# A graph kernel that takes part of its destination rows in pairs from a table of next rows, with ScalarE laying them beside the source rows

## The chip, the cores and the metric

One core of one Trainium2 chip runs the program. The metric is the device time of one execution in microseconds, median of several runs.

## The reference, cut to what matters

```
x = (50000, 64) float32; src, dst = 50000 edges, sorted by dst; three layers:
    xi = x[dst];  xj = x[src]
    m = concatenate([xi, xj - xi])                        # 128 wide
    h = relu(m @ w1 + b1) @ w2 + b2                       # 128 -> 256 -> 64
    x = segment_sum(h, dst) / max(count(dst), 1)          # relu between layers
out = layernorm(x_in + x)
```

Every layer needs, for each edge, the row of its destination and that of its source. Since `dst` is sorted, edges of one destination stand together (a run). `dst` is drawn as 50000·u², so runs are long for small node numbers and there are many nodes without any edge.

## The kernel before

Edges are cut into NG = 98 groups of 512 (128 partitions by T = 4). GpSimd issues every gather: one indirect DMA fetches one row for each partition, so a half of a group takes four. There are four buffers (SLOTS), `rows0` to `rows3`, each with a near half (destination row) and a far half (source row).

The program runs in five stages, and on GpSimd, which issues in program order, they follow each other:

1. Destination pass: 98 x 4 gathers of `x[dst]` (L434, `rows<-x_in,idx`). SyncE writes each group out to the table `xi_rows` (L338) and loads the next index tile.
2. Meanwhile the other engines count the edges of each node. VectorE and ScalarE build one-hot rows (L771, L775, L627), TensorE adds them up, and the counts give each node its place in the list of runs. ScalarE then builds `node_table`, which holds each node's 64 values and two place words, in 98 tiles `xt` (L638 load, L656 fill, L660 store), and loads `same_run` (L648, L650). GpSimd waits for the table after its destination pass.
3. Layer 0: 98 x 4 gathers from `node_table` (L434). The near half comes back from `xi_rows` by a plain load on SyncE (L350). TensorE transposes both halves (L537), multiplies (L595, L563) and transposes sums back (L576). ScalarE copies and applies relu (L677, L685, L701), and VectorE keeps places (L851, L852) and runs the sums (L887). SyncE loads index and near half of a group once the group four before it is transposed.
4. Layers 1 and 2: 98 x 4 gathers each, from the table of the layer before.
5. Norm: 98 x 2 gathers of paired rows (L451), with a table twice as wide.

`pick_pair` (L841) is a constant that layer 2 needs. A new layer's first gather waits until the last rows of the one before are stored.

Of the kernel before, what the change touches and what calls it, by code (L numbers as in the profile page):

```python
# [44 lines left out]
P = 128  # L45
N = 50000
# [16 lines left out]
XT_SLOTS = 7  # L63
XT_ROUNDS = NG // XT_SLOTS
CHUNK = R // XT_ROUNDS
# [3 lines left out]
OH_ROUNDS = NG * T // OH  # L69


def uses(k):

    return -(-(NG - k) // SLOTS)

# [6 lines left out]
def program(nc, x, src, dst, dst_next, dst_prev, dst_line, dst_line_back, w1, b1, w2, b2, out):  # L82
    ctx = ExitStack()
    with ctx:
# [18 lines left out]

        def by_group(table):
            return table[0:R, :].rearrange("(g p t) d -> g p (t d)", p=P, t=T)

# [19 lines left out]
        same_run = sb("same_run", [P, R], U8)  # L126
# [5 lines left out]
        pick_pair = sb("pick_pair", [NG, NG + 2, D], BF16)  # L132
        hi_i = sb("hi_i", [P, NG * T], I32)
        lo_i = sb("lo_i", [P, NG * T], I32)
        hi = sb("hi", [P, NG * T])
        lo = sb("lo", [P, NG * T])
        oh_hi = sb("oh_hi", [P, 2, OH // 2, NG], BF16)
# [16 lines left out]
        place_t = sb("place_t", [P, 2, NG, T])  # L154
# [3 lines left out]
        xt = [sb(f"xt{k}", [P, T, W]) for k in range(XT_SLOTS)]  # L158
        idx = [sb(f"idx{k}", [P, T], I32) for k in range(SLOTS)]
        rows = [sb(f"rows{k}", [P, T, PITCH]) for k in range(SLOTS)]  # L160
        flat = [r[:, :, :].rearrange("p t w -> p (t w)") for r in rows]
        feat = [sb(f"feat{k}", [P, G]) for k in range(2)]
        hidden = [sb(f"hidden{k}", [P, HH, G]) for k in range(2)]

        value = [sb(f"value{k}", [P, G]) for k in range(2)]
        sums = [sb(f"sums{k}", [P, G + 1]) for k in range(2)]
# [19 lines left out]
                    (mask_ps[0][:, :], mask_ps[1][:, :], feat_ps[0][:, :], feat_ps[1][:, :])]  # L186
# [22 lines left out]
        place_made = sem("place_made")  # L209
        facts_made = sem("facts_made")  # L210
        xt_loaded = sems("xt_loaded", XT_SLOTS)
        xt_filled = sem("xt_filled")
        xt_stored = sems("xt_stored", XT_SLOTS)
# [54 lines left out]
        def over_groups(eng, step, lag=0, first=1, size=SLOTS):  # L268


            for i in range(first):
                for k in range(size):
                    step(i, k)
            with eng.Fori(first, NG // size) as i:  # L274
                for k in range(size):
                    step(i, k)
            for n in range(NG // size * size, NG + lag):
                step(n // size, n % size)

# [37 lines left out]
        def _(sp):  # L317
# [7 lines left out]
            sp.wait_ge(edges_in, 48)  # L325

            def first(i, k):
                n = i * SLOTS + k
                if exists(n) and not (isinstance(i, int) and i == 0):
                    wait(sp, xi_stored[k], 16 * i)  # L330
                    sp.dma_start(idx[k][:, :], dst_row[:, cols(n)]).then_inc(idx_loaded[k], 16)
                if exists(n - 2):
                    s = slot_of(k, 2)
                    sp.wait_ge(gathered[s], 16 * T * (slot_uses(i, k, 2) + 1))
                    if isinstance(n, int) and n - 2 + SLOTS >= NG:

                        sp.dma_start(idx[s][:, :], src_i[:, cols(s)]).then_inc(idx_loaded[s], 16)
                    sp.dma_start(by_group(xi_rows)[bass.ds(n - 2, 1), :, :].rearrange("a p (t d) -> p (a t) d", t=T),  # L338
                                 rows[s][:, :, xi_part(0)]).then_inc(xi_stored[s], 16)

            over_groups(sp, first, lag=2)
            for l in range(L):
# [6 lines left out]
                def load_near(i, k):  # L349
                    sp.dma_start(rows[k][:, :, xi_part(l)],  # L350
# [4 lines left out]
                if l == 0:  # L355
                    for k in range(SLOTS):
                        sp.wait_ge(xi_stored[k], 16 * uses(k))
# [10 lines left out]
                def load(i, k):  # L368
# [7 lines left out]
                    load_near(i, k)  # L376

                over_groups(sp, load)
# [31 lines left out]
        def _(pool):  # L410
# [6 lines left out]
            pool.iota(iota_hi[:, :], [[1, NG]], base=0, channel_multiplier=0, allow_small_or_imprecise_dtypes=True)  # L417
            pool.drain().then_inc(constants, 1)
# [7 lines left out]
            def gather(table, turn, ready, places):  # L426


                def step(i, k):
                    if isinstance(i, int) and i == 0:  # L430
                        ready(k)
                    wait_alone(pool, idx_loaded[k], 16 * (turn * uses(k) + i + 1))
                    for t in range(T):
                        pool.indirect_dma_start(  # L434
                            out=places(k, t), out_offset=None, in_=table,
                            in_offset=bass.IndirectOffsetOnAxis(ap=idx[k][:, t:t + 1], axis=0)).then_inc(gathered[k], 16)
                over_groups(pool, step)

            def gather_pairs(table):

                def step(i, k):
                    n = i * 2 * SLOTS + k
                    s, at = k % SLOTS, k % 2 * 2
                    if isinstance(n, int) and n == 0:
                        edges_ready(L - 1)(0)
                    if k % 2 == 0:
                        wait_alone(pool, idx_loaded[k // 2], 16 * ((L + 1) * uses(k // 2) + i + 1))
# [8 lines left out]
            def nothing(k):  # L456
                pass

            def nodes_ready(k):
                if k == 0:  # L460
                    for j in range(XT_SLOTS):
                        pool.wait_ge(xt_stored[j], 16 * XT_ROUNDS)

            def edges_ready(l):

                def ready(k):
                    if k == 0:
                        pool.wait_ge(zero_row_in, 16 * L)
                        for j in range(SLOTS):
                            pool.wait_ge(made_stored[j], 16 * uses(j) * (l + 1))  # L470
                            if l == L - 1:
                                pool.wait_ge(behind_stored[j], 16 * behind_uses(j))
                return ready

            def near_half(k, t):
                return rows[k][:, t, 0:D]

            def far_half(l):
                return lambda k, t: rows[k][:, t, xj_part(l)]

            def far_half_and_places(k, t):
                return rows[k][:, t, D:D + W]

            gather(x, 0, nothing, near_half)
            gather(node_table, 1, nodes_ready, far_half_and_places)
            gather(edge_rows[0], 2, edges_ready(0), far_half(1))
            gather(edge_rows[1], 3, edges_ready(1), far_half(2))
# [4 lines left out]
        def _(pe):  # L492
# [20 lines left out]
            for a, steps in enumerate((4, 5, 11, 11)):  # L513
                pe.wait_ge(upto_step, steps)
                for t in range(T):
                    last = pe.transpose(facts_ps[a][:, t, :], facts[:, a, t:G:T], ident[0:NG, 0:NG])
                last.then_inc(facts_turned, 1)

# [4 lines left out]
            pe.wait_ge(pairs_picked, 1)  # L523
            for l in range(L):
                at = l * NG

                def stages(i, k):
                    n = i * SLOTS + k
                    if exists(n):

                        pe.wait_ge(gathered[k], 16 * T * ((l + 1) * uses(k) + i + 1))
# [472 lines left out]
```

## Time and profile before

| | us |
|---|---|
| median of 3 runs (2276.99 to 2278.34) | 2278.16 |
| the profiled execution, its own time | 2277.2 |
| its span, first to last instruction | 2275.3 |
| GpSimd busy | 1678.5 |
| TensorE busy | 1384.9 |
| ScalarE busy | 1272.0 |
| VectorE busy | 1220.6 |

The time of an execution is 1.9 us more than its span. Busy time leaves out the issuing of DMAs by SyncE and ScalarE, and on GpSimd it leaves out a part of each gather that shows as idle time put down to "issue". The row of each gather has a start, a duration and that idle time ahead of it.

### The profile page before, as it was taken

Reading aid. Unit: us, or ns where it says so; the run is one execution under the profiler, and the core shown is the slowest. Engines: PE = TensorE matmul, PEld = TensorE weight load, DVE = VectorE, ACT = ScalarE, POOL = GpSimd, SP = SyncE. Lnnn points to the kernel's source line nnn. Section 1 sums busy time; section 2 is a strip of 40 time slices with the busy share of each in tenths; the row PEclk is TensorE's granted clock in tenths of the full one; section 3 lists DMA queues with packets and bytes.
Section 4 is the critical chain, followed back from the end, with each engine's and each line's share of the span. In section 5 each row is a group of like instructions: output and inputs, shape, how many; then the busy total and the mean of one; then the engine's idle time right before and its main releaser. Section 6 shows DMA issues by size and latency. Waiting matters only on the chain.

```text
span 2275.3 us, 38392 instructions
## 1 busy us (share of the span) xinstructions
PE 1384.9 (61%) x6593; PEld 715.9 (31%) x6593; DVE 1220.6 (54%) x3085; ACT 1272.0 (56%) x2845; POOL 1678.5 (74%) x1778
## 2 busy tenths in 40 slices
PE   6840000008888888868888888868888888820000
PEld 2310000004444444434444444434444444410000
DVE  8970000004444444436666666656666666658877
ACT  7941100005655555545555555546666667668888
POOL 7777777777777777757777777757777777747776
PEclk9975555559999999989999999989999999965555
DMA  3269972233344334424444434435555555545555
GB/s 79 52 143 230 232 177 55 52 62 77 80 81 80 80 79 81 81 59 81 78 80 80 80 79 78 79 61 105 104 107 105 105 106 105 105 106 156 154 153 141
DMA packets 557275, 229.02 MB, mean 101 GB/s; under 512 B 463037, under 2 KB 527042, under 8 KB 557254
## 3 DMA queue, kind: packets, MB, share of 16 engines
q0 software_dynamic: 56448, 64.74, 18.4%
q1 hardware_dynamic: 298496, 78.63, 15.3%
q10 hardware_dynamic: 202310, 85.43, 14.2%
q14 instruction: 15, 0.12, 0.0%
q8 instruction: 6, 0.10, 0.0%
HBM read 137.27 MB, written 90.42 MB: 100 GB/s over the span
## 4 chain that ended last, share of the span: by engine, by line
POOL 50%; issue 30%; DMA 13%; DVE 3%; PE 2%; SPq 1%; POOLq 1%; DVEq 0%; ACT 0%; ACTq 0%
POOL rows L434 48%; DMA rows<-edge_rows,idx 8%; DMA idx<-start_of 2%; POOL rows L451 2%; DMA rows<-x_in,idx 1%; DMA idx<-dst_row 1%; DVE hidden L933 1%; PE feat_ps L537 1%; DVE hidden L953 1%; PE hidden_ps L595 1%; PE value_ps L563 1%; POOLq L274 0%; PE back_ps L576 0%; DVEq L933 0%; SPq L338 0%
## 5 line engine op out<-in xcount | busy, mean ns | idle before, releaser
L434 POOL DMA_INDIRECT rows<-edge_rows,idx x784 | 739.7, 944 | 267.5 <-issue 227.1
L595 PE MATMUL hidden_ps<-feat,w_sb 128*128 128x512 f32 x1176 | 587.9, 623 | 14.3 <-DVE feat L859 7.6
L537 PE MATMUL feat_ps<-ident,rows 128*128 128x128 f32 x1176 | 192.8, 287 | 554.7 <-DMA rows<-xi_rows 352.3
L434 POOL DMA_INDIRECT rows<-x_in,idx x392 | 375.5, 958 | 120.3 <-issue 115.2
L434 POOL DMA_INDIRECT rows<-node_table,idx x392 | 369.9, 944 | 119.5 <-issue 119.5
L685 ACT ACTIVATE value<-value_ps,b_sb 64x256 f32<-64x256 f32 x588 | 276.8, 471 | 297.9 <-PE value_ps L563 283.8
L701 ACT ACTIVATE hidden<-hidden_ps,b_sb 128x512 f32<-128x512 f32 x588 | 395.6, 687 | 58.5 <-PE hidden_ps L595 43.0
L677 ACT ACTIVATE feat<-feat_ps 64x512 f32<-64x512 f32 (+1 forms) x294 | 174.5, 594 | 420.9 <-PE feat_ps L537 392.6
L537 PEld LDWEIGHTS feat_ps<-ident,rows 128*128 128x128 f32 x1176 | 126.5, 142 | 790.1 <-issue 564.1
L859 DVE TENSOR_TENSOR_SCAN feat<-same_run,feat,feat_ps 64x512 f32<-64x512 f32 (+1 forms) x194 | 248.0, 1278 | 141.5 <-PE feat_ps L537 137.9
L563 PE MATMUL value_ps<-hidden,w_sb 128*64 128x256 f32 x2352 | 319.6, 392 | 0.4 <-ACT hidden L701 0.4
L887 DVE TENSOR_TENSOR_SCAN sums<-mask_ps,sums,value 65x512 f32<-65x512 f32 x194 | 248.0, 1278 | 106.9 <-ACT value L685 103.5
L595 PEld LDWEIGHTS hidden_ps<-feat,w_sb 128*128 128x128 f32 x1176 | 200.6, 190 | 276.2 <-issue 270.5
L451 POOL DMA_INDIRECT rows<-edge_rows,idx x196 | 190.7, 973 | 79.4 <-issue 62.9
L851 DVE COPY end_of<-rows 128x4 int32 (+1 forms) x98 | 17.4, 177 | 379.2 <-DMA rows<-node_table,idx 378.6
L903 DVE TENSOR_TENSOR_SCAN sums<-mask_ps,sums,value 128x512 f32<-128x512 f32 x98 | 125.9, 1284 | 131.9 <-ACT value L685 131.7
L576 PEld LDWEIGHTS back_ps<-ident,sums 65*128 65x128 f32 (+1 forms) x1180 | 178.0, 207 | 22.0 <-issue 13.3
L576 PE MATMUL back_ps<-ident,sums 65*128 65x65 f32 (+1 forms) x1180 | 179.4, 274 | 8.6 <-DVE sums L887 4.4
L563 PEld LDWEIGHTS value_ps<-hidden,w_sb 128*64 128x64 f32 x2352 | 142.6, 136 | 71.9 <-issue 3.7
L730 ACT ACTIVATE sq<-hidden,neg_mean 128x64 f32<-128x64 f32 x392 | 136.3, 348 | 14.5
L933 DVE SCALAR_TENSOR_TENSOR hidden<-rows,own_scale 128x64 f32<-128x64 f32 x392 | 95.0, 282 | 62.3 <-DMA rows<-edge_rows,idx 62.0
L627 ACT ACTIVATE made_all<-iota_lo,lo_offset 128x512 bf16<-128x512 int16 x196 | 122.3, 711 | 1.1 <-PE hidden_ps L504 1.0
(92 smaller groups left out, 1109.5 us busy)
## 6 DMA issues: line engine op xcount, KB each, us to landing
edge_rows<-made_all ACTq DMA_DIRECT2D x392, 128.0 KB
rows<-edge_rows SPq DMA_DIRECT2D x196, 128.0 KB, 2.8
rows<-edge_rows,idx POOLq DMA_INDIRECT x980
node_table<-xt ACTq DMA_DIRECT2D x98, 132.0 KB
xi_rows<-rows SPq DMA_DIRECT2D x98, 128.0 KB, 2.4
xt<-x_in ACTq DMA_DIRECT2D x98, 128.0 KB, 2.9
rows<-xi_rows SPq DMA_DIRECT2D x98, 128.0 KB, 2.5
rows<-x_in SPq DMA_DIRECT2D x98, 128.0 KB, 2.1
```

What stands on the lines that cost most here:

```text
L434: pool.indirect_dma_start(out=places(k, t), out_offset=None, in_=table, in_offset=bass.IndirectOffsetOnAxis(ap=idx[k][:, t:t + 1], axis=0) ...
L451: pool.indirect_dma_start(out=flat[s][:, a * 2 * D:(a + 1) * 2 * D], out_offset=None, in_=table, in_offset=bass.IndirectOffsetOnAxis(ap=id ...
L537: last = pe.transpose(feat_ps[k % 2][:, t:G:T], rows[k][:, t, 0:2 * D], ident[:, :])
L563: last = pe.matmul(value_ps[e * D:(e + 1) * D, :], w2_sb[:, l, h, :], hidden[b][:, h, e * G // 2:(e + 1) * G // 2], start=(h == 0), stop=( ...
L576: last = pe.transpose(back_ps[:, t, 0:wide], sums[k % 2][0:wide, 1 + t:G + 1:T], ident[0:wide, 0:wide])
L595: pe.matmul(hidden_ps[:, h, :], w1_sb[:, l, h * P:(h + 1) * P], feat[b][:, :], start=True, stop=True).then_inc(hidden_made, 1)
L677: act.activation(feat[k % 2][by_copy, :], feat_ps[k % 2][by_copy, :], ACT.Copy)\
L685: last = act.activation(value[b][0:D, e * G // 2:(e + 1) * G // 2], value_ps[e * D:(e + 1) * D, :], ACT.Identity, bias=b2_sb[e * D:(e + 1) ...
L701: act.activation(hidden[b][:, h, :], hidden_ps[:, h, :], ACT.Relu, bias=b1_sb[:, l * HH + h:l * HH + h + 1]).then_inc(hidden_kept, 1)
L730: act.activation(sq[:, :], res[k][:, t, :], ACT.Square, bias=neg_mean[:, t:t + 1], accum_out=var[k][:, 0, t:t + 1]).then_inc(squared, 1)
L859: dve.tensor_tensor_scan(along(l, feat[k % 2][xi_part(l), :]), same_run[xi_part(l), bass.ds(n * G, G)], along(l, feat_ps[k % 2][xi_part(l) ...
L887: dve.tensor_tensor_scan(along(l, sums[b][0:D + 1, 1:G + 1]), mask_ps[b][0:D + 1, :], along(l, value[b][0:D + 1, :]), carry, ALU.mult, ALU ...
```

## The change

- The destination pass ends after EARLY = 36 groups. The first 36 groups of layer 0 take their near half from `xi_rows` as before.
- For groups 36 to 97 of layer 0, two more gathers a group fetch 128 words each from a new table `next_rows`, at `dst * 64` words: the row of a node and the row that follows it in the table. `next_rows` holds in row i the values of node i if it has an edge, else those of the next node that has one. So of two neighbouring edges the second's row is either the first's own or the next in the table. ScalarE copies both rows into the near half (L873), one group ahead, and VectorE overwrites the second with the first's where both edges have the same destination (L1062, COPY_PREDICATED).
- `next_rows` is made during layer 0's first 28 groups, two rows of each of 7 segments a partition at a time: SyncE loads x and a mask (L458, L459), VectorE runs two COPY_PREDICATED of 128x7x64 (L1049), SyncE stores (L464). Seven more gathers fetch the first row after each segment (L642). GpSimd waits for the whole table before group 36.
- `node_table` is made otherwise. x is loaded into one large tile `arena` in 7 pieces while the one-hot rows are built (L803). The places go to DRAM and come back in a layout by partition (L815, L817); 7 fills and 7 stores of 128 x 14,784 bytes follow (L821, L824). `same_run` and the buffers `feat`, `hidden`, `value`, `sums` share `arena`'s memory afterwards; `same_run` is loaded at group 35 of layer 0 by 4 DMAs, and `pick_pair` is made at the start of layer 1.
- Layers 1, 2 and the norm are as before.

```diff
-            gather(x, 0, nothing, near_half)
-            gather(node_table, 1, nodes_ready, far_half_and_places)
-            gather(edge_rows[0], 2, edges_ready(0), far_half(1))
-            gather(edge_rows[1], 3, edges_ready(1), far_half(2))
+            over_groups(pool, gather_destinations, count=EARLY)
+            pool.wait_ge(after_made, 1)
+            for j in range(SEGS):
+                pool.indirect_dma_start(out=after_rows[:, j, :], out_offset=None, in_=x, ...
+            for l in range(L):
+                gather_layer(l)
...
+                    if late:                                    # GpSimd, gather_layer
+                        wait_alone(pool, pair_idx_loaded[k], 16 * (i - early_uses() + 1))
+                        for a in range(T // 2):
+                            pool.indirect_dma_start(
+                                out=paired_rows[k][:, 2 * a:2 * a + 2, :]..., in_=row_and_next,
+                                in_offset=bass.IndirectOffsetOnAxis(ap=pair_idx[k][:, 2 * a:2 * a + 1], axis=0))\
+                                .then_inc(paired[k], 16)
+                    wait_alone(pool, idx_loaded[k], 16 * (gathers_before(l, k) + i + 1))
+                    gather(k, table, far_half(l, k))
+                    if l == 0 and isinstance(n, int) and n == EARLY - 1:
+                        for j in range(SLOTS):
+                            pool.wait_ge(ahead_stored[j], 16 * sum(1 for c in range(NEXT_CHUNKS) if c % SLOTS == j))
...
+                        if late:                                # TensorE
+                            pe.wait_ge(chosen, n - EARLY + 1)
...
+                    if l == 0 and exists(n + 1) and (late or ...):    # ScalarE, behind the relus of group n
+                        act.wait_ge(paired[s_next], 16 * (T // 2) * (use + 1))
+                        act.activation(near_half(0, s_next), paired_rows[s_next][:, :, :], ACT.Copy).then_inc(copied, 1)
...
+                    if late and exists(n):                      # VectorE, at the head of group n
+                        wait_alone(dve, copied, n - EARLY + 1)
+                        wait_alone(dve, pair_same_loaded[k], 16 * (i - early_uses() + 1))
+                        dve.copy_predicated(near_half(0, k)[:, 1:T:2, :], pair_same[k][:, 1:T:2]...,
+                                            paired_rows[k][:, 0:T:2, :]).then_inc(chosen, 1)
...
+                    if l == 0 and late is False:                # SyncE, behind index and near half of group n
+                        c = n - SLOTS
+                            wait_alone(sp, ahead_made, c + 1)
+                            store_ahead(c, k)
+                        c, s, u = n - 1, slot_of(k, 1), slot_uses(i, k, 1)
+                                wait_alone(sp, ahead_stored[s], 16 * u)
+                            load_ahead(c, s)
```

On GpSimd, from the end of the destination pass into layer 0, the program before has these rows (a row is an instruction or a run of equal ones; the loop rows are ISA, REGISTER_ALU and branches):

```order
L434 DMA rows<-x_in,idx 128x64 x8
L434 DMA rows<-node_table,idx 128x66 x16
L274 UNCONDITIONAL_BRANCH
L274 ISA
L434 DMA rows<-node_table,idx 128x66 x8
L258 ISA
L434 DMA rows<-node_table,idx 128x66 x8
L274 REGISTER_ALU
L274 COMPARE_AND_BRANCH
```

After the change, from layer 0's first loop to the head of the loop over its groups from 36 on:

```order
L579 DMA rows<-node_table,idx 128x66 x16
L347 REGISTER_ALU
L347 COMPARE_AND_BRANCH
L579 DMA rows<-node_table,idx 128x66 x48
L367 UNCONDITIONAL_BRANCH
L367 ISA
L602 DMA paired_rows<-next_rows,pair_idx 128x128 x2
L331 ISA
L579 DMA rows<-node_table,idx 128x66 x4
L602 DMA paired_rows<-next_rows,pair_idx 128x128 x2
L579 DMA rows<-node_table,idx 128x66 x4
```

A late group has six gathers where it had four, and its two pair gathers stand ahead of its four source gathers.

On ScalarE, one group inside layer 0's late loop, after the change (before, the row L873 and its ISA are not there):

```order
L842 REGISTER_ALU
L844 ACTIVATE arena<-feat_ps 128x512
L852 ACTIVATE arena<-value_ps,b_sb 64x256 x2
L867 ISA
L868 ACTIVATE arena<-hidden_ps,b_sb 128x512
L867 REGISTER_ALU
L868 ACTIVATE arena<-hidden_ps,b_sb 128x512
L873 ACTIVATE rows<-paired_rows 128x4x64
L877 ISA
L877 DMA edge_rows<-made_all 128x256
```

The copy of the next group's paired rows stands behind this group's two relus (L868) and ahead of the store of finished rows.

On SyncE, one group in layer 0's first loop, after the change (before, only the rows of index and near half, as L347 and L350):

```order
L475 ISA
L475 DMA idx<-src_i 128x4
L478 ISA
L478 DMA rows<-xi_rows 128x4x64
L464 REGISTER_ALU
L464 ISA
L464 DMA next_rows<-early 896x1x128
L331 ISA
L458 REGISTER_ALU
L458 ISA
L458 DMA ahead_skip<-skipped 128x7x2
L459 DMA early<-x_in 128x7x128
```

Three more DMAs stand behind each group's two, in the same queue.

## Rows read from the trace of the kernel before

**Rows 1.** The page: busy us (share of the span) and number of instructions.

```profile
PE 1384.9 (61%) x6593; PEld 715.9 (31%) x6593; DVE 1220.6 (54%) x3085; ACT 1272.0 (56%) x2845; POOL 1678.5 (74%) x1778
```

**Rows 2.** The chain of work that ended last, shares of the span.

```profile
POOL 50%; issue 30%; DMA 13%; DVE 3%; PE 2%; SPq 1%; POOLq 1%; DVEq 0%; ACT 0%; ACTq 0%
```

**Rows 3.** Groups on GpSimd: busy us, mean ns, idle before.

```profile
L434 POOL DMA_INDIRECT rows<-x_in,idx x392 | 375.5, 958 | 120.3 <-issue 115.2 <-DMA idx<-dst_row 4.0 <-DVE idx L744 1.1
L434 POOL DMA_INDIRECT rows<-node_table,idx x392 | 369.9, 944 | 119.5 <-issue 119.5
L451 POOL DMA_INDIRECT rows<-edge_rows,idx x196 | 190.7, 973 | 79.4 <-issue 62.9 <-DVE hidden L953 16.2 <-DMA idx<-pair_row 0.3
```

**Rows 4.** Timeline around layer 0's two ends: start us, us, engine.

```profile
499.58 0.94 POOL L434 DMA_INDIRECT rows<-node_table,idx  x1 [0.30 <-issue]
...
987.67 0.95 POOL L434 DMA_INDIRECT rows<-node_table,idx  x1 [0.30 <-issue]
...
990.37 0.66 PE L537 MATMUL feat_ps<-ident,rows 128*128 128x128 f32 x4 [0.95 <-DMA rows<-node_table,idx]
...
1002.99 0.94 POOL L434 DMA_INDIRECT rows<-edge_rows,idx  x1 [14.37 <-DMA edge_rows<-made_all]
```

**Rows 5.** Timeline of the counting stage and the constant behind it.

```profile
136.31 0.61 ACTq L638 DMA_DIRECT2D xt<-x_in  x1
...
136.67 0.70 ACT L627 ACTIVATE made_all<-iota_lo,lo_offset 128x512 bf16<-128x512 int16 x1
...
142.54 1.29 DVE L800 SCALAR_TENSOR_TENSOR facts<-upto,has 98x512 f32<-98x512 f32 x2
...
157.96 3.48 DVE L841 COPY pick_pair<-pick 98x6400 bf16<-98x6400 bf16 x1
...
157.73 4.52 POOL L434 DMA_INDIRECT rows<-x_in,idx  x1 [0.30 <-issue]
```

**Rows 6.** All queues in 150 to 152.5 us.

```profile
DMA packets 1387, 0.83 MB, mean 334 GB/s; under 512 B 763, under 2 KB 1346, under 8 KB 1386
```

**Rows 7.** Windows: us, busy (x) by engine, PEclk, DMA share, GB/s.

```profile
200.00:320.00 120.00, 0.00 (x0) 0.00 (x0) 0.00 (x0) 14.12 (x67) 90.73 (x97) 0.50 0.95 232
330.00:490.00 160.00, 0.00 (x0) 0.00 (x0) 0.00 (x0) 0.00 (x0) 120.99 (x129) 0.50 0.28 53
520.00:980.00 460.00, 388.38 (x1933) 209.59 (x1932) 215.42 (x553) 268.61 (x462) 347.74 (x369) 1.00 0.40 80
```

**Rows 8.** Queue q10 in layer 2, queue q1 in the norm: packets, MB, share.

```profile
q10 hardware_dynamic: 99757, 24.78, 24.3%
...
q1 hardware_dynamic: 30816, 22.64, 34.1%
```

**Rows 9.** Timeline of one group of layer 0.

```profile
975.21 0.66 PE L537 MATMUL feat_ps<-ident,rows 128*128 128x128 f32 x4 [0.75 <-DMA rows<-node_table,idx]
...
977.45 1.98 PE L595 MATMUL hidden_ps<-feat,w_sb 128*128 128x512 f32 x4
...
979.48 0.69 ACT L701 ACTIVATE hidden<-hidden_ps,b_sb 128x512 f32<-128x512 f32 x1 [0.17 <-PE hidden_ps L595]
```

**Rows 10.** Windows of 1 us at layer 1's end, columns as in rows 7.

```profile
1501.00:1502.00 1.00, 0.00 (x0) 0.00 (x0) 1.00 (x2) 0.00 (x0) 0.00 (x0) 1.00 0.00 0
1502.00:1503.00 1.00, 0.41 (x4) 0.44 (x4) 0.45 (x1) 0.00 (x0) 0.00 (x0) 0.83 0.39 131
```

**Rows 11.** Timeline of TensorE at layer 0's first groups.

```profile
506.52 1.08 PE L537 MATMUL feat_ps<-ident,rows 128*128 128x128 f32 x4 [352.34 <-DMA rows<-xi_rows]
508.29 3.78 PE L595 MATMUL hidden_ps<-feat,w_sb 128*128 128x512 f32 x4 [0.69 <-ACT feat L677]
...
514.08 1.98 PE L595 MATMUL hidden_ps<-feat,w_sb 128*128 128x512 f32 x4
```

**Rows 12.** Groups on VectorE: busy us, mean ns.

```profile
L771 DVE TENSOR_TENSOR oh_hi<-iota_hi,hi 128x392 bf16<-128x392 f32 x98 | 55.6, 567 | 8.0 <-PE hidden_ps L504 6.4
...
L960 DVE TENSOR_TENSOR made_all<-hidden,var 128x256 f32<-128x256 f32 x98 | 41.3, 422 | 0.1
```

More of the change, by code:

```diff
@@ L69, with early_uses @@
 OH_ROUNDS = NG * T // OH
+SHARE = (OH_ROUNDS - 1) // PIECES
 def uses(k):
     return -(-(NG - k) // SLOTS)
+def early_uses():
+    return EARLY // SLOTS
 def behind_uses(k):
@@ L367, in _, with load @@
                     load_near(0, k)
-                def load(i, k):
+                def load(i, k, late):
                     if isinstance(i, int) and i == 0:
@@ L424, in _, with gather @@
                                base=-NG, pattern=[[1, NG + 2]], channel_multiplier=1).then_inc(constants, 1)
[L426 to L437, printed above, removed]
+            def gather(k, table, places):
+                for t in range(T):
+                    pool.indirect_dma_start(
+                        out=places[:, t, :], out_offset=None, in_=table,
+                        in_offset=bass.IndirectOffsetOnAxis(ap=idx[k][:, t:t + 1], axis=0)).then_inc(gathered[k], 16)
@@ L664, in _ @@
-            table(0)
-            with act.Fori(1, XT_ROUNDS) as i:
-                table(i)
+            for a in range(PIECES):
+                load_nodes(a)
+                with act.Fori(1 + a * SHARE, 1 + (a + 1) * SHARE) as i:
+                    signs(i)
+            for i in range(1 + PIECES * SHARE, OH_ROUNDS):
+                signs(i)
+            act.wait_ge(place_made, 1)
+            act.dma_start(place_rows.rearrange("a (h c) -> h a c", c=G), place_of_rows[:, :, :]).then_inc(place_stored, 16)
@@ L668, in _, with stages @@
+            act.wait_ge(node_stored, 16 * PIECES)
             for l in range(L):
                 at = l * NG
-                def stages(i, k):
+                def stages(i, k, late):
                     n = i * SLOTS + k
+                    if l == 0 and isinstance(n, int) and n == EARLY - 1:
+                        act.wait_ge(line_stored, 32)
+                        for c in range(2):
+                            for a in range(2):
+                                act.dma_start(same_run[xi_part(a), c * R // 2:(c + 1) * R // 2],
+                                              goes_on[a:a + 1, c * R // 2:(c + 1) * R // 2].broadcast_to([D, R // 2]))\
+                                    .then_inc(runs_in, 16)
```

377 lines of the change are left out of this document (265 added, 112 removed).

## The prediction

> **What bounds the kernel now.** I read the page first. Busy shares mislead here: TensorE 61%, GpSimd 74%, nobody near full [rows 1]. The chain that ended last says more: GpSimd 50% and "issue" 30%, so four fifths of the span is one engine's own sequence [rows 2]. The groups on GpSimd explain it: a gather is busy 0.944 to 0.973 us, and 119.5 us of idle for 392 gathers (0.305 each) is put down to issue [rows 3]. A gather thus costs 1.25 us of GpSimd, a group of four 4.99 us, and no other engine ended that idle time in layer 0. Layer 0 confirms it: first gather at 499.58, last at 987.67 plus 0.95, so 489.0 us for 392, or 1.248 each [rows 4]. In it TensorE is busy 388 of 460 us and waits for gathers; VectorE has 215, ScalarE 269 [rows 7]. What counts is the number of gathers, and whether GpSimd ever waits.
>
> **What the change does to the sum.** I sum against the profiled execution's own time, 2277.2; its span is 1.9 less, and the median of the runs is 1 more.
>
> 1. *Gathers.* The destination pass took 392. Now it takes 36 x 4 = 144, plus 7 for the rows after the segments, plus 62 x 2 = 124 pair gathers: 275, so 117 fewer, x 1.248 = **-146.0**. A pair gather is 512 bytes wide a partition, as those of the norm, 0.973 against 0.944 [rows 3]: 124 x 0.03 = **+3.7**. A late group is then 4 x 1.248 + 2 x 1.277 = 7.55 us.
>
> 2. *The constant.* One gather took 4.52 us, while VectorE's 3.48 us copy for `pick_pair` ran [rows 5]. It moves into the gap ahead of layer 1, where GpSimd idles 14.37 us [rows 4]: **-3.6** here, and I add **+1** there, as the copy ends near the first gather (0 to 3.6).
>
> 3. *Start of layer 0.* GpSimd's own work would reach layer 0 at 3.8 (499.58 less the pass's 375.5 + 120.3 [rows 3, 4]) + 151 x 1.248 = 192, plus some 3 us for gathers that are longer than the median: 195. The table must be ready by then. ScalarE's last one-hot row ends at 137.4 and the facts at 143.8, 6.4 later [rows 5]. ScalarE runs these back to back, so 7 loads at 0.61 to issue and two small ones ahead of them push the end to about 143. Facts are at 149.5, the places (1,024 columns) at 150.3, places to DRAM and back two small DMAs at an estimated 2.5 to 3, first fill 0.4: the stores begin at 156. They are 128 x 392 x 264 bytes = 13.25 MB. The rate is the open price. Slow end: the queues moved 232 GB/s at 95% share, 53 of them the base traffic [rows 7], which leaves 179: 74 us, ready at 232. Fast end: 334 GB/s in 2.5 us [rows 6], leaving 281: 47 us, ready at 205 with landing. These stores have far larger pieces than either, so I take 205: **+9.5**. The least is 0.
>
> 4. *Layer 0's first 28 groups carry the new table.* Each adds a load and a store of 459 KB in 896 pieces of 512 bytes each, and 896 pieces of 8 bytes. Engine time of a packet: 24.3% of 16 x 470 us over 99,757 packets is 18.3 ns at 248 bytes; 34.1% of 16 x 220 us over 30,816 is 39 ns at 735 [rows 8]. Between them, 512 bytes is 29.5 ns. So 1,792 x 29.5 / 16 = 3.3 us, small pieces at most 1.0, and the base 0.40 x 5.0 = 2.0 [rows 7]: 6.3 us of DMA time in 5.0. But in bytes it is 1.33 MB in 5 us, 266 GB/s, less than the 334 seen. So 0 to 28 x 1.3 = 37 us. GpSimd is fed four groups ahead: the index DMA goes out about 1 us after a group's transposes, its gather starts about 13.5 after them (three groups of 4.99 less the 1.76 from last gather to transposes [rows 4]); with some 2.5 to land, 10 us may be lost before it waits. Also, SyncE waits for a chunk ahead of its next index, but VectorE makes that chunk within the same group's turn, an estimated 6 us after the transposes and inside that slack. I take **+4**, nearer the byte rate.
>
> 5. *VectorE.* Two COPY_PREDICATED of 448 columns a group: 0.422 at 256 columns and 0.567 at 392 [rows 12] give 0.6 each, double that as upper end. VectorE's 2.3 us a group [rows 7] become 3.5 to 4.7, below 5.0, so hidden. Might they hold GpSimd up as the copy of item 2 did? Two-input instructions of 0.567 us ran 98 times in the counting stage [rows 12] and the gathers around them stood at 0.94; in the norm, where VectorE is full of such, they were 0.973. So 0.03 for each of 484 gathers at most where they act as there, 14 us; lower end 0; if they lock like item 2's copy, 56 x 0.6 + 62 x 0.3 = 52. I take **+2**.
>
> The Trainium skill (SBUF — State Buffer, the "DVE blocks DMA" trap) says a VectorE copy in a two-port mode locks GpSimd out of writing descriptors. The 4.52 us gather agrees. By that rule `pick_pair` costs its length wherever a gather meets it, and a predicated copy costs 52 only if it runs in such a mode, which no row here shows.
>
> 6. *The late group's chain.* From a group's transposes to its second relu's end is 975.21 to 980.17, 4.96 us [rows 9]. Behind it now: the copy of 256 columns (at most the relu's 0.69, say 0.46), VectorE's choice of 128 (0.3) and three hand-overs at 0.17 to 0.2. That is 6.3, below the 7.55 of GpSimd: **0**, and 1.2 us spare. If that cover is gone, each us over costs 62. The layer's tail has a colder TensorE: **+2.5**.
>
> Sum: -146.0 + 3.7 - 3.6 + 1 + 9.5 + 4 + 2 + 2.5 = -126.9. 2277.2 - 126.9 = 2150.3, in the median's terms **2151**.
>
> **Rivals.**
>
> - *Late table.* The stores run at 179 GB/s, or ScalarE is held while 1.8 MB loads of 7,168 pieces are handed over during counting (the largest DMA whose issue I can read has 512 pieces, 0.61 us [rows 5]). For: DMA is near full in 200 to 320 us [rows 7]. Against: the larger pieces. At 179 GB/s, +27: 2178. If each of 7 issues blocks for its transfer at 232 GB/s (7.9 us), +51: 2202.
> - *The ahead table saturates the queues*: 37 less the 10 of slack, +23: 2174. With SyncE's waits in line, up to 2190.
> - *TensorE's clock drops in each late group.* Warm, it works 4.2 us (977.45 + 1.98 less 975.21) and then has 3.3 us with nothing. The granted clock fell from its level of 2.4 GHz to that of 1.2 around 1502.8, with 0.41 us of work in two [rows 10]. At layer 0's start the first product of 508.29 took 3.78 at the low level and that of 514.08 took 1.98, so it came back within 5.8 us of steady work [rows 11]. At the low level, transposes take 1.08 for 0.66 [rows 9, 11]. If each group starts low and rises after 5 us, that 5 us does 2.8 of its work, the train ends at 6.2, the chain at 8.5: +0.95 x 62 = +59, 2210. Against: a group late by that much leaves only about 2 us idle, the clock stays, and the next runs 6.3 and catches up. So GpSimd remains the pace. The Trainium skill (TensorE: Matmul & The Clock Gate, HAM oscillation) warns that a gap between bursts of matmuls that recurs each turn brings the clock down at each; by it this rival holds for every group, 2210. The rows agree that gaps bring the clock down, not that they add up.
> - *Slower than before, by the same mechanism gone further.* TensorE stays at the low level for the whole of late groups: train 6.9 to 8.0, group 9.0 to 10.1. The gain of 127 is gone at 7.55 + 127/62 = 9.6 us a group. At 10.1: +158, 2309. Against: the clock rose inside steady work at layer 0's start [rows 11].
> - *The predicated copies lock GpSimd*: +50, 2201.
> - *Pair gathers issue as many small pieces*, so that the change doesn't do what it says: at twice a gather's 0.944, +117, 2268.
>
> **How the numbers follow.** Chances: forecast (2131 to 2172) 0.60; late table 0.14; saturation 0.10; clock 0.05; locks 0.04; pair gathers dear 0.02; slower, by the clock or something of its size, 0.05. The low bound, 2131, takes items 2 (at layer 1), 3, 4, 5 and 6 at nothing: 2277.2 - 146.0 + 3.7 - 3.6, rounded up by 0.3 for the median. The high one takes late table, saturation and locks each alone: 2205. That leaves about 0.12 above (clock, dear pair gathers, slower). Faster by over 0.2% (4.6 us, what a measurement can tell): all but the last case, 0.94; within it 0.01; slower 0.05.
>
> **What would show it.** Right: the first gather from `node_table` at 195 to 210; late groups 7.5 us apart with idle on GpSimd all "issue"; early ones 5.0; pair gathers 0.97 us. Wrong: GpSimd idle until `node_table<-arena` (item 3); idle until an index in the first 32 groups, with DMA share near 1 (item 4); gathers of over 1.2 us beside COPY_PREDICATED (item 5); TensorE transposes released by COPY_PREDICATED instead of gathers, PEclk below 0.9 and late groups over 7.7 us (item 6).

## The result, and the profile after

The changed kernel takes 2184.6 us (median, 2177.78 to 2185.53, 4 runs) beside 2277.57 for the kernel before: ratio 0.9585, 95% interval 0.9566 to 0.9605. The forecast was 2151 with a range of 2131 to 2205. The gain is real and the time lies in the range, but 92 us came of the 127 in the sum. The profiled execution took 2185.53, so the sum's 2150.3 is missed by 35.2 there.

The gather groups on GpSimd (busy us, mean ns, idle ahead) answer to [rows 3]:

```profile
L579 POOL DMA_INDIRECT rows<-node_table,idx x392 | 390.4, 996 | 119.5 <-issue 117.0 <-DMA idx<-src_i 2.4
...
L579 POOL DMA_INDIRECT rows<-x_in,idx x144 | 140.0, 972 | 62.9 <-issue 40.8 <-DMA xi_rows<-rows 20.4 <-DMA idx<-dst_row 1.2
L602 POOL DMA_INDIRECT paired_rows<-next_rows,pair_idx x124 | 117.1, 944 | 54.3 <-issue 54.3
```

392 destination gathers became 144, and 124 pair gathers came, at 944 ns like the others. But the gathers from `node_table` have a mean of 996 ns where they had 944, and 20.4 us of idle time are put down to `xi_rows`. The timeline of GpSimd gives the places, answering to [rows 4]:

```profile
167.02 0.94 POOL L579 DMA_INDIRECT rows<-x_in,idx  x1 [0.30 <-issue]
187.12 0.94 POOL L579 DMA_INDIRECT rows<-x_in,idx  x1 [19.16 <-DMA xi_rows<-rows]
...
215.83 0.94 POOL L579 DMA_INDIRECT rows<-node_table,idx  x1 [0.30 <-issue]
...
416.03 0.94 POOL L602 DMA_INDIRECT paired_rows<-next_rows,pair_idx  x1 [0.30 <-issue]
...
455.05 0.94 POOL L602 DMA_INDIRECT paired_rows<-next_rows,pair_idx  x1 [16.86 <-issue]
...
895.93 0.94 POOL L579 DMA_INDIRECT rows<-node_table,idx  x1 [0.31 <-issue]
912.87 1.63 POOL L579 DMA_INDIRECT rows<-edge_rows,idx  x1 [15.99 <-DMA edge_rows<-made_all]
```

Layer 0's last gather ends at 896.87 instead of 988.62, 91.75 earlier, and nothing that matters is won or lost behind it: layer 1's first gather is 90.1 earlier, the norm's 89.9, the end 91.7. So the missing 35 us lie ahead of 897, in three places:

| place | forecast | measured |
|---|---|---|
| first gather from `node_table` | 204.5 | 215.83 |
| first 36 groups (144 gathers; without holds or waits 179.7) | 185.7 | 200.2 |
| last 62 groups | 464 to 468 and 2.5 of tail | 480.8 |

The second row's 20.2 us over 144 gathers of 0.944 are in 27 gathers of over 1.0 us each. The third row's excess is one wait of 16.86 us at 455. A late group otherwise takes 7.49 us, six gathers, with "issue" alone ahead of each.

Windows of the three stretches (us, busy, PEclk, DMA share, GB/s) answer to [rows 7]:

```profile
150.00:190.00 40.00, 2.21 (x10) 1.54 (x10) 7.79 (x22) 2.92 (x7) 15.97 (x17) 0.50 0.96 371
216.00:400.00 184.00, 145.95 (x652) 77.22 (x653) 101.32 (x240) 89.25 (x154) 144.07 (x132) 0.89 0.89 207
430.00:440.00 10.00, 0.00 (x0) 0.00 (x0) 0.00 (x0) 0.00 (x0) 6.36 (x7) 0.50 1.03 208
440.00:450.00 10.00, 6.01 (x21) 3.19 (x21) 2.63 (x7) 3.22 (x6) 0.00 (x0) 0.70 1.06 217
460.00:860.00 400.00, 273.19 (x1137) 141.61 (x1135) 141.72 (x380) 175.34 (x327) 302.44 (x321) 0.87 0.26 54
```

The DMA engines are full in 150 to 190 and in 430 to 450, and it is there that GpSimd stands. In 216 to 400 they are 0.89 full, and GpSimd waits for an index 8 times, 0.3 us each.

### The profile page after: what moved, and what is told of

The parts are those of the page before. It is cut to its first block, busy times and chain, and to the rows that moved or that the text cites. A ratio compares the mean times of both kernels' runs of the same rounds, so it can differ in the third digit from the quotient of the medians.

```text
span 2183.7 us, 37524 instructions
## 1 busy us (share of the span) xinstructions
PE 1449.2 (66%) x6587; PEld 741.8 (34%) x6587; DVE 1270.0 (58%) x3215; ACT 1268.9 (58%) x2816; POOL 1588.1 (73%) x1662
## 4 chain that ended last, share of the span: by engine, by line
POOL 48%; issue 26%; DMA 19%; DVE 3%; PE 2%; SPq 1%; ACT 1%; POOLq 0%; DVEq 0%; ACTq 0%
POOL rows L579 41%; DMA rows<-edge_rows,idx 8%; POOL paired_rows L602 5%; DMA idx<-start_of 2%; POOL rows L626 2%; DMA xi_rows<-rows 2%; DMA rows<-x_in,idx 2%; DMA pair_idx<-dst_word 2%; DMA idx<-dst_row 1%; DVE arena L1151 1%; PE feat_ps L704 1%; DMA rows<-node_table,idx 1%; PE value_ps L730 1%; DVE arena L1171 1%; DMA idx<-src_i 1%
## 5 line engine op out<-in xcount | busy, mean ns | idle before, releaser
L762 PE MATMUL hidden_ps<-arena,w_sb 128*128 128x512 f32 x1176 | 613.4, 646 | 12.7 <-DVE arena L1074 4.5
L852 ACT ACTIVATE arena<-value_ps,b_sb 64x256 f32<-64x256 f32 x588 | 276.1, 470 | 333.9 <-PE value_ps L730 317.4
L868 ACT ACTIVATE arena<-hidden_ps,b_sb 128x512 f32<-128x512 f32 x588 | 394.8, 686 | 84.8 <-PE hidden_ps L762 68.3
L730 PE MATMUL value_ps<-arena,w_sb 128*64 128x256 f32 x2352 | 350.6, 423 | 0.4 <-ACT arena L868 0.4
L1074 DVE TENSOR_TENSOR_SCAN arena<-arena,feat_ps 64x512 f32<-64x512 f32 (+1 forms) x196 | 250.5, 1278 | 155.6 <-PE feat_ps L704 152.4
L1102 DVE TENSOR_TENSOR_SCAN arena<-mask_ps,arena 65x512 f32<-65x512 f32 x196 | 250.4, 1278 | 140.8 <-ACT arena L852 140.2
L762 PEld LDWEIGHTS hidden_ps<-arena,w_sb 128*128 128x128 f32 x1176 | 212.7, 202 | 300.6 <-issue 293.5
L743 PEld LDWEIGHTS back_ps<-ident,arena 65*128 65x128 f32 (+1 forms) x1180 | 178.9, 207 | 23.1 <-issue 12.4
L579 POOL DMA_INDIRECT rows<-x_in,idx x144 | 140.0, 972 | 62.9 <-issue 40.8
L743 PE MATMUL back_ps<-ident,arena 65*128 65x65 f32 (+1 forms) x1180 | 180.4, 277 | 7.9 <-DVE arena L1102 4.4
```

Source lines behind the costliest of these rows:

```text
L579: pool.indirect_dma_start(out=places[:, t, :], out_offset=None, in_=table, in_offset=bass.IndirectOffsetOnAxis(ap=idx[k][:, t:t + 1], axis ...
L730: last = pe.matmul(value_ps[e * D:(e + 1) * D, :], w2_sb[:, l, h, :], hidden[b][:, h, e * G // 2:(e + 1) * G // 2], start=(h == 0), stop=( ...
L743: last = pe.transpose(back_ps[:, t, 0:wide], sums[k % 2][0:wide, 1 + t:G + 1:T], ident[0:wide, 0:wide])
L762: pe.matmul(hidden_ps[:, h, :], w1_sb[:, l, h * P:(h + 1) * P], feat[b][:, :], start=True, stop=True).then_inc(hidden_made, 1)
L852: last = act.activation(value[b][0:D, e * G // 2:(e + 1) * G // 2], value_ps[e * D:(e + 1) * D, :], ACT.Identity, bias=b2_sb[e * D:(e + 1) ...
L868: act.activation(hidden[b][:, h, :], hidden_ps[:, h, :], ACT.Relu, bias=b1_sb[:, l * HH + h:l * HH + h + 1]).then_inc(hidden_kept, 1)
```

## The experiments

Twelve kernels. Each is the changed kernel with one edit unless it says otherwise. The kernel before ran beside each set; it read 2278.41 beside the first four, 2274.72 beside the next, then 2280.96 and 2275.94, so the ratios compare better than the medians (the changed kernel: 0.9585). "Held" is the sum over gathers of what each takes beyond 0.944; for e8_both_early32 it is over its 128 early gathers.

| run | median us | ratio, 95% interval | first `node_table` gather | held, early 144 | idle in late groups beyond issue |
|---|---|---|---|---|---|
| changed kernel | 2184.60 | 0.9585 (0.9566 to 0.9605) | 215.83 | 20.2 | 16.8 |
| e1_runs_by_group | 2168.77 | 0.9519 (0.9503 to 0.9535) | 215.80 | 21.5 | 0.6 |
| e2_small_stores | 2174.14 | 0.9538 (0.9520 to 0.9556) | 198.87 | 23.3 | 16.8 |
| e3_no_ahead_copies | 2167.33 | 0.9516 (0.9501 to 0.9532) | 212.77 | 0.5 | 17.4 |
| e4_copy_on_dve | 2209.55 | 0.9697 (0.9681 to 0.9713) | 212.52 | 20.1 | 15.9, and 25.2 held |
| e5_ahead_earlier | 2162.87 | 0.9507 (0.9491 to 0.9523) | 212.47 | 4.0 | 16.2 |
| e6_ahead_add | 2182.46 | 0.9595 (0.9579 to 0.9611) | 212.39 | 19.7 | 16.2 |
| e7_both | 2148.62 | 0.9443 (0.9427 to 0.9458) | 200.26 | 17.6 | 0.2 |
| e8_both_early32 | 2152.12 | 0.9460 (0.9444 to 0.9476) | 193.99 | 19.5 | 0.4 |
| e9_all | 2139.90 | 0.9378 (0.9365 to 0.9391) | 199.36 | 3.8 | 0.2 |
| e10_copy_on_dve_moved | 2201.50 | 0.9646 (0.9632 to 0.9661) | 217.05 | 21.1 | 16.1, and 16.1 held |
| e11_both_on_dve | 2181.18 | 0.9588 (0.9572 to 0.9604) | 212.55 | 21.5 | 16.8 |
| e12_ahead_waits | 2163.64 | 0.9507 (0.9491 to 0.9522) | 212.25 | 5.5 | 15.9 |

### Large pieces on ScalarE's queue: e1, e2, e7, e8

```diff
-                act.dma_start(same_run[xi_part(a), c * R // 2:(c + 1) * R // 2], ...   # group 35, 4 DMAs
+                sp.dma_start(same_run[xi_part(a), bass.ds(at, count)], ...            # 836 columns a late group
```

> The only change: same_run is not loaded by four DMAs of 1,568 KB at group 35 but in 61 steps on SyncE's queue, 106 KB a late group in rows of 832 bytes. Theory A (large pieces on ScalarE's queue hold up the small transfers that GpSimd waits for): the single wait of 16.9 us at 455 goes, late groups keep 7.49 us, total 16 to 17 us less than the changed kernel, near 2168 for its 2184.6. Rival (the wait at 455 comes from SyncE standing in order behind TensorE, not from the bytes of same_run): the wait stays somewhere in the first late groups, total within 2 us of 2184.6. Second rival (the added DMAs on SyncE's queue delay the pair indices in each late group): late groups over 7.6 us, total 2180 or more.

The wait at 455 is gone, and the total fell by 15.8. The four DMAs of 1,568 KB are in rows of 25,088 bytes and were handed over in one burst; the 61 steps are of 836 columns, a little over 100 KB each. Row size and burst were changed together, so the run shows that the way `same_run` was loaded made the wait, not which of the two did. Behind them, the last gather of group 38 ended at 438.19 and was only taken up at 441.63, 3.4 us later, where 1.75 is usual [rows 4]. The timeline of that place, and the four DMAs (KB each, median us to landing):

```profile
437.25 0.94 POOL L579 DMA_INDIRECT rows<-node_table,idx  x1 [0.30 <-issue]
441.63 0.17 DVE L1066 COPY end_of<-rows 128x4 int32 x1 [11.83 <-DMA rows<-node_table,idx]
...
arena<-goes_on ACTq DMA_DIRECT2D x4, 1568.0 KB, 23.6
```

The chain puts 35.18 us down to one index transfer of 2 KB (`pair_idx<-dst_word`), issued at 418.74.

```diff
-                act.dma_start(by_part(node_table)[:, a * PIECE:(a + 1) * PIECE, :], ...
+                for h in range(4):      # a quarter of the rows each, 3,696 bytes a partition
+                    act.dma_start(by_part(node_table)[:, at:to, :], ...
```

> The only change: each of the seven stores of node_table becomes four, so that a partition's piece is 3,696 bytes and not 14,784; the bytes are the same. Theory A (the DMA engines take turns by piece, so a small transfer waits for as many large pieces as it has small ones): GpSimd's wait of 19.2 us for xi_rows shrinks to 5 or less, the first gather from node_table starts near 201 for 215.8, total 11 to 16 us less, 2169 to 2174. Rival (bytes: 13 MB at 371 GB/s fill the queues for 35 us whatever their cut): the same wait, total within 3 us of 2184.6.

It is not the number of bytes: in 150 to 190 us the queues moved 371 GB/s before and 361 now, yet GpSimd's longest wait fell from 19.16 to 2.81, and the first gather from `node_table` came 17.0 us earlier. SyncE's queue (SPq, the time it takes to hand a DMA over) shows how the small ones fared, the changed kernel first, then e2_small_stores:

```profile
170.56 4.00 SPq L446 DMA_DIRECT2D xi_rows<-rows  x1
174.61 10.96 SPq L445 DMA_DIRECT2D idx<-dst_row  x1
185.61 1.32 SPq L446 DMA_DIRECT2D xi_rows<-rows  x1
```

```profile
172.76 1.42 SPq L446 DMA_DIRECT2D xi_rows<-rows  x1
177.85 0.50 SPq L443 DMA_DIRECT2D idx<-src_i  x1
178.40 1.38 SPq L446 DMA_DIRECT2D xi_rows<-rows  x1
```

```profile
150.00:190.00 40.00, 2.22 (x10) 1.54 (x10) 7.43 (x21) 2.89 (x7) 28.47 (x30) 0.50 1.01 361
```

The total fell by 10.5 and not by 17.0: the early gathers are held 3.1 us more, those of layers 1 and 2 have a mean of 0.947 and not 0.944 (1.8 us; e1_runs_by_group and e3_no_ahead_copies have the same, so it is not this edit), and the rest is in parts of under 1 us. A DMA engine that holds a piece of 14,784 bytes serves a queue of 256-byte pieces one turn at a time: that is the reading, and the trace shows its effect, not the turns. The edit changed a second thing: 28 stores take ScalarE longer to hand over than 7, so the last one goes out at 185.3 us instead of 159.4, fewer stand in the queue at a time, and the table is ready at 194.4 instead of 187.7. No run has large pieces at that pace, so the size of the pieces is the likely cause and not shown apart from the pace. The Trainium skill (DMA: Bandwidth & Descriptors, Queues, rings and completion order) says that an engine goes round its queues and drains a packet of some 9 to 17 descriptors before it changes over. The runs are in line with such turns; how much one turn holds, none of them shows.

> Stores of node_table in pieces of 3,696 bytes and same_run in 61 steps on SyncE's queue together. Theory A: the two waits (19.2 at 187, 16.9 at 455) are separate, so the gains add: 2184.6 less 15.8 less 10.5 = 2158, ratio to the kernel before near 0.947. Rival (a transfer held at one place is late at the other, the gains overlap): 2164 or more.

The gains add: by the ratios 32 us, where e1 and e2 give 26 together. Each ratio is known to about 4 us, so the 6 beyond the sum are not clear of noise. Its gathers of layers 1 and 2, back at 0.944, and the early ones, held 17.6 for 21.5 and 23.3, are where it shows. The wait at 455 is gone; that for `xi_rows` is down to one of 0.86 and one of 3.27 us.

> As e7_both, and EARLY is 32 for 36: four groups fewer in the destination pass (16 gathers) and four more late groups (8 pair gathers), 8 gathers of 1.248 fewer. Theory (gathers on GpSimd alone set the pace): 10 us less than e7_both, near 2148, if its 2158 holds. Rival (next_rows is not complete when GpSimd reaches group 32, since its last chunk is made in group 27): GpSimd waits there, gain under 5 us, 2153 or more.

A miss for the theory as I put it. GpSimd is through with its own 135 gathers at 176.0 and then waits 17.97 us, but for `node_table<-arena`, not for `next_rows`:

```profile
175.08 0.94 POOL L659 DMA_INDIRECT after_rows<-x_in,after_row  x1 [0.30 <-issue]
193.99 0.94 POOL L596 DMA_INDIRECT rows<-node_table,idx  x1 [17.97 <-DMA node_table<-arena]
```

With 32 groups the pass ends 18 us ahead of the table; with 36 (e7_both) the table is ready at 194.4 and the pass, with its two waits, ends at 200. The two would meet between these, near 35 groups; no run has that number.

### What holds a gather: e3, e5, e6, e12

```diff
-                        dve.copy_predicated(ahead[:, k, :, r, :], ahead_skip[k]..., later)
+                        dve.tensor_copy(ahead[:, k, 0:1, r, 0:1], ahead[:, k, 0:1, r, 1:2])     # e3
+                        dve.tensor_tensor(ahead[:, k, :, r, :], ahead[:, k, :, r, :], later, ALU.add)   # e6
```

> Leaves out part of the computation: the 56 predicated copies of 448 columns that make next_rows are one-element copies here, so next_rows holds plain rows of x; all loads and stores of it stay. Theory B (a predicated copy of this form keeps a running gather from ending until it is over): all gathers of layer 0 are at 0.944, mean of the early ones 944 for 1098, total 20 us less, near 2164.5. Rival (the gathers are stretched because the DMA queues are 0.89 full in that stretch): the early gathers keep a mean near 1.1 us, total within 3 us of 2184.6.

> Leaves out part of the computation: the 56 predicated copies become additions of the same two tiles of 448 columns, so next_rows holds sums of rows. Theory B3 (any VectorE instruction with two inputs in SBUF and its output there holds gathers): early gathers keep a mean near 1.08, total within 5 us of 2184.6. Rival B4 (the hold belongs to the copies: plain ones and predicated ones): early gathers at 0.944 to 0.96, total 17 to 20 us less, 2165 to 2168.

Without the copies no early gather is over 1.0 us, while the DMA share of 216 to 400 is 0.93 (the window of e3_no_ahead_copies, columns as in [rows 7]): not the queues.

```profile
216.00:400.00 184.00, 153.75 (x739) 81.98 (x739) 85.43 (x265) 102.79 (x178) 138.34 (x147) 0.96 0.93 215
```

With additions the hold is the same, 19.7: not the predicate. I took it for the two inputs in SBUF that both forms have; e4_copy_on_dve below shows that an instruction with one input does it too. Yet the predicated copies of the late groups held nothing. The timeline of the changed kernel shows what differs:

```profile
335.21 1.28 DVE L1102 TENSOR_TENSOR_SCAN arena<-mask_ps,arena 65x512 f32<-65x512 f32 x1 [1.98 <-ACT arena L852]
...
336.03 1.80 POOL L579 DMA_INDIRECT rows<-node_table,idx  x1 [0.30 <-issue]
...
336.41 0.63 DVE L1049 COPY_PREDICATED early<-ahead_skip,early 128x448 f32<-128x448 int32 x1
...
337.19 0.67 DVE L1049 COPY_PREDICATED early<-ahead_skip,early 128x448 f32<-128x448 int32 x1 [0.15 <-DVE early L1049]
...
603.65 0.94 POOL L579 DMA_INDIRECT rows<-node_table,idx  x1 [0.31 <-issue]
...
604.36 0.31 DVE L1060 COPY_PREDICATED rows<-pair_same,paired_rows 128x128 f32<-128x128 int32 x1 [0.78 <-ACT rows L873]
604.90 0.94 POOL L602 DMA_INDIRECT paired_rows<-next_rows,pair_idx  x1 [0.30 <-issue]
```

The early copies start at 336.41 while the scan of 335.21 still runs; the gather that began under the scan ends at 337.83, 0.79 after the first copy's end (337.04). The late copy of 604.36 (L1060 is the choice that the text on the change has at L1062) came from idle, as it waits for ScalarE, and the gather across it keeps 0.94.

```diff
 # e5: the two copies stand behind the store to made_all, ahead of the scan
 # e12: they stay, and one line is added ahead of them
+                            wait(dve, summed, at + m + 1)
                         make_ahead(n, i, k)
```

> The only change: VectorE makes its chunk of next_rows (two predicated copies) behind the store of the group's rows (made_all), not directly behind the running scan. In the changed kernel every held gather stands at a pair of copies that starts as the scan ends, while the lone predicated copies of the late groups, which start from idle, hold nothing. Theory B1 (a predicated copy of 448 columns holds a gather wherever it stands): early gathers keep a mean near 1.09, total within 4 us of 2184.6. Rival B2 (only what starts directly behind the scan holds GpSimd): early gathers at 0.944, total 18 to 20 us less, near 2165.

> Beside the changed kernel, one wait: VectorE starts its chunk of next_rows only when the scan ahead of it has signalled its end, instead of as soon as its pipeline takes the instruction. Theory B2 in its narrow form (the hold needs the copy to start while the scan still runs; the two overlap by 0.08 us in the trace): early gathers near 0.944 to 0.97, held under 6 us, total 2163 to 2172. Rival B2b (it is the order behind a scan and not the overlap): early gathers stay near 1.09, total within 5 us of 2184.6.

Both bring 18 us by the ratio (21 to 22 by the medians), the second with one wait and the same instructions in the same order. In e12_ahead_waits:

```profile
296.17 1.28 DVE L1102 TENSOR_TENSOR_SCAN arena<-mask_ps,arena 65x512 f32<-65x512 f32 x1 [0.67 <-ACT arena L852]
...
297.12 0.94 POOL L579 DMA_INDIRECT rows<-node_table,idx  x1 [0.30 <-issue]
297.63 0.66 DVE L1049 COPY_PREDICATED early<-ahead_skip,early 128x448 f32<-128x448 int32 x1 [0.18 <-DVE arena L1102]
...
298.37 0.94 POOL L579 DMA_INDIRECT rows<-node_table,idx  x1 [0.30 <-issue]
...
298.44 0.66 DVE L1049 COPY_PREDICATED early<-ahead_skip,early 128x448 f32<-128x448 int32 x1 [0.15 <-DVE early L1049]
```

The copy starts 0.18 us behind the scan's end, and both gathers that it crosses take 0.94. What is left, 4.0 and 5.5 us, is in gathers that begin while such a copy already runs.

### Who lays the rows: e4, e10, e11, and all together: e9

```diff
-                        act.activation(near_half(0, s_next), paired_rows[s_next][:, :, :], ACT.Copy).then_inc(copied, 1)
+                        dve.tensor_copy(near_half(0, k), paired_rows[k][:, :, :]).then_inc(copied, 1)
```

> The only change: VectorE, not ScalarE, copies the paired rows to the near half, at the head of its own group ahead of its predicated copy, so no longer one group ahead. Theory C (late groups are paced by GpSimd alone, the copy has slack and does not disturb gathers): late groups 7.5 us, total within 3 us of 2184.6. Rival C1 (VectorE's plain copy of 256 columns holds up gathers as pick_pair's did): up to its length of 0.3 us a late group, late gathers above 0.944 in the mean, +5 to +19 us. Rival C2 (VectorE comes to the copy late, behind its scan, so that the chain becomes longer than GpSimd's 7.49): late groups 7.6 to 8.5 us, +7 to +60 us, transposes released by COPY_PREDICATED with GpSimd idle for an index.

43 late gathers are over 1.0, held by 25.2 us: C1 in kind, but by 0.41 a group and not by the copy's 0.27. Late groups don't wait otherwise, so C2 is out. The copy stood directly behind the scan. One place of the 43:

```profile
460.96 1.28 DVE L1100 TENSOR_TENSOR_SCAN arena<-mask_ps,arena 65x512 f32<-65x512 f32 x1 [0.98 <-ACT arena L852]
461.73 1.51 POOL L579 DMA_INDIRECT rows<-node_table,idx  x1 [0.30 <-issue]
462.16 0.27 DVE L1055 COPY rows<-paired_rows 128x256 f32<-128x256 f32 x1
462.68 0.31 DVE L1058 COPY_PREDICATED rows<-pair_same,paired_rows 128x128 f32<-128x128 int32 x1 [0.26 <-DVE rows L1055]
```

The gather ends at 463.24, 0.81 us after the end of the plain copy (462.43), and in all 43 this distance is 0.81 to 0.83; the predicated copy, which starts 0.26 us after the plain one has ended, sets no end. So the hold needs neither a predicate nor two inputs in SBUF: a predicated copy, an addition and a plain copy of 128 to 448 columns all do it behind the scan, and the one-element copies of e3_no_ahead_copies, at the same place, do not. What it is in the wider ones that holds, their width or something that goes with it, no run separates.

> As e4_copy_on_dve, VectorE copies the paired rows, but one group ahead and behind made_all, no longer directly behind the scan; beside the changed kernel only this copy is moved from ScalarE. Theory B2 (a copy holds gathers only where it directly follows the scan): late gathers back at 0.944 to 0.96, total 2182 to 2190. Rival (a plain copy holds gathers anywhere, as pick_pair's 3.48 us did): late gathers held as in e4_copy_on_dve, 15 to 25 us in sum, 2200 to 2210.

My number was missed and the rival's met, but not by its mechanism. Timeline of two places:

```profile
508.78 1.28 DVE L1102 TENSOR_TENSOR_SCAN arena<-mask_ps,arena 65x512 f32<-65x512 f32 x1 [1.40 <-ACT arena L852]
...
509.55 1.51 POOL L579 DMA_INDIRECT rows<-node_table,idx  x1 [0.30 <-issue]
...
509.98 0.28 DVE L1056 COPY_PREDICATED rows<-pair_same,paired_rows 128x128 f32<-128x128 int32 x1
...
546.51 0.94 POOL L579 DMA_INDIRECT rows<-node_table,idx  x1 [0.30 <-issue]
...
547.09 0.48 DVE L1091 COPY rows<-paired_rows 128x256 f32<-128x256 f32 x1
```

The plain copy, moved, holds nothing. In 12 of its 62 places it starts some 0.6 us into a gather, as here, and is itself the slower one, 0.44 to 0.49 us for 0.28; started in the first third of a gather it keeps its 0.28 to 0.30. But the predicated copy no longer waits for ScalarE and now starts directly behind the scan, and this one of 0.28 us holds the gather of 509.55 to 511.06, 0.80 after its own end. In the changed kernel the same instruction cost nothing.

> Beside the changed kernel, VectorE does both the copy of the paired rows and the predicated choice, one group ahead, behind made_all, so that nothing of it directly follows the scan. In e10_copy_on_dve_moved the copy held nothing there, while the choice, which by then directly followed the scan, held 29 gathers. Theory B2: late gathers at 0.944 to 0.95 in the mean, held under 4 us in sum, total 2183 to 2192. Rival (VectorE's share of the pair work holds GpSimd wherever it stands): held 15 us or more, total 2198 or more.

With neither of the two behind the scan, no late gather is over 1.0, and VectorE does the work at no cost. The choice of ScalarE was not needed; that nothing followed the scan was.

> e7_both with VectorE's chunk of next_rows made behind made_all, as in e5_ahead_earlier. Theory (three separate losses: large pieces at the table, large pieces at same_run, copies directly behind the scan): e7_both's 2148.6 less the 13.6 us of gather time that the move saves on its profile (17.6 held there, 4.0 left in e5_ahead_earlier), and 6 us more of scatter either way: 2129 to 2137, ratio to the kernel before near 0.937. Rival (with the table's wait gone, gathers freed from the copies meet the next limit, the indices of SyncE's queue beside the chunks): 2140 or more.

2139.9 us, ratio 0.9378, the fastest version, 47 us below the changed kernel by the two ratios. The ratio met the forecast's 0.937, the median did not, its whole set being 3 us slower. The waits at 187 and 455 are 3 us together, the early gathers' hold 3.8.

## Why the prediction came out as it did

1. *Gathers.* Right: 117 fewer at 1.248. The +3.7 for pair gathers was wrong, they take 0.944; the 0.973 of the norm belongs to the norm.
2. *The constant.* Right within a microsecond: the destination pass lost its 4.52 us gather, and layer 1's first gather is 1.63 long.
3. *Start of layer 0.* This step failed in its mechanism. Of the sub-steps, ScalarE ended its one-hot rows at 137.3 as before, so the seven loads cost nothing; the stores began at 152.1, not 156, and ran at near 371 GB/s, not 281, so the table was ready at 187.7, earlier than the 205 I took. I priced how long the stores take and only asked whether GpSimd waits for them. It waited for something else: the small transfers of its own pass, 19.2 us, in the wait on `xi_stored`, a buffer being free only when its store has landed. First gather 11.3 us later than forecast, 20.8 after the 195 at which GpSimd alone would have come; the 9.5 that I had given to the table covered, by luck, part of a wait of another cause.
4. *The chunks' traffic.* +4 forecast, 0 measured (its 8 waits for an index are 0.3 us each, no more than "issue" takes). The byte rate was the right guide.
5. *VectorE.* The term that was mis-sized: +2 forecast, 20.2 measured. I listed a lock as a rival with 0.04 and priced it at 50 for all copies; real is 0.36 for each early copy and nothing for a late one. My own sign for it, gathers of over 1.2 us beside COPY_PREDICATED, is in the trace. And I misread [rows 12]: the gathers beside the 98 two-input instructions of the counting stage keep 0.94, but there it is VectorE that waits. The timeline of the kernel before:

```profile
61.08 0.94 POOL L434 DMA_INDIRECT rows<-x_in,idx  x1 [0.30 <-issue]
61.16 0.57 DVE L771 TENSOR_TENSOR oh_hi<-iota_hi,hi 128x392 bf16<-128x392 f32 x1
...
62.33 0.94 POOL L434 DMA_INDIRECT rows<-x_in,idx  x1 [0.30 <-issue]
62.41 0.57 DVE L771 TENSOR_TENSOR oh_hi<-iota_hi,hi 128x392 bf16<-128x392 f32 x1
```

   86 of the 98 stand 0.08 or 0.09 us behind a gather's start, at its pitch of 1.25. A lock between the two engines was to be seen there before the change, by the phase of the starts and not by the durations.
6. *The late chain.* Right in its result, pitch 7.49. But TensorE's granted clock has a mean of 0.87 in 460 to 860: 13 of the 62 late groups start at the low level (transposes of 0.97 to 1.11 us for 0.65), and COPY_PREDICATED, not a gather, released the transposes of 28, two of the signs that I had named for a failure. From transposes to the second relu's end, forecast at 6.3, such groups take up to 7.9 us, more than the pitch. The groups behind them catch up, as I had argued against the rival: transposes at 688.72, 697.46, 704.94 and 711.21, while GpSimd's gathers keep their 1.25.
7. *Left out.* `same_run` at group 35. The diff has it, and I gave it no term: 16.6 us, for the same reason as item 3.

The rivals "late table", "saturation" and "pair gathers dear" did not happen, "clock" happened in some groups and cost nothing, and "locks" did in part. The time fell in the range because the terms that I missed sum to about what I had given to the late table. That is luck: the range was wide enough for them on account of cases that did not happen.

## What to carry to other kernels

When a load or store is made larger and fewer, ask not only when it is done but what small transfers share the DMA engines with it meanwhile: cut it, or spread it over the loop. A VectorE instruction of some hundred columns from SBUF to SBUF (a predicated copy, an addition or a plain copy) is best not queued directly behind a long one on a core where GpSimd issues gathers; a wait of 0.2 us, or another place in the loop, was worth 18 us. Whether two engines share a lock, read from the phase of their starts. Give each DMA in a diff a line in the sum, also those that move from one place to another.

## What was not expected of the hardware

- A gather that starts under a scan with such an instruction queued behind it ends 0.78 to 0.83 us after that instruction's end, whether it lasts 0.28 (e10_copy_on_dve_moved), 0.63 (changed kernel) or is a plain copy of 0.27 (e4_copy_on_dve); the same instructions from idle let a gather that already runs finish in 0.94. The Trainium skill (SBUF — State Buffer, SBUF: two separate sides) says that of a GpSimd instruction and a VectorE one in a two-port mode, or with two SBUF inputs against a GpSimd one that reads SBUF, whoever starts first has the shared port for the whole instruction. e12_ahead_waits and e5_ahead_earlier agree: what they still hold are gathers that begin while a copy runs. The changed kernel, by the starts in its trace, does not: its gather of 336.03 began 0.38 us before the copy that held it. That VectorE counts as first from its place in the queue is my reading, and what it holds in the chip stays open.
- In the changed kernel a gather that began 0.1 us after the scan (230.81, scan 230.72) was not held, and one that began 0.2 after it (247.92, scan 247.70) was. Of those that began later one escaped here (317.24, 0.31 after its scan), and in e10_copy_on_dve_moved some that began up to 0.55 after; why stays open.
- Pieces of 14,784 bytes left a DMA of 2 KB 10.96 us in hand-over at SyncE, where 0.50 is usual.
